# Routed experts in passes of two blocks instead of four, with two input buffers, stores issued by ScalarE, and combine weights applied ahead of the second product

## The chip, the cores and the metric

The kernel runs on one core of a Trainium2 chip. Its time is device microseconds (us); a measurement of this kernel is the median of some runs. The engines are TensorE (PE, with its weight loads PEld), VectorE (DVE), ScalarE (ACT), GpSimd (POOL) and SyncE (SP). Each has a sequencer of its own, which reads that engine's instructions in order, executes branches, register loads and waits itself, and hands the rest to the engine; in the rows its instructions stand under PEldq, SPq and so on.

## The reference

Eight sequences of 256 tokens of width 512 pass through cross attention and then through a mixture of experts.

```python
x = x + xattn(layernorm(x), ctx)                     # top 54 of 256 scores kept
h = layernorm(x).reshape(-1, 512)                    # 2048 tokens
scores = softmax(h @ gate_w.T)                       # 16 experts
topk_w, topk_ids = top_k(scores, 6); topk_w /= topk_w.sum(-1)
for e in range(16):
    g, u = split(h @ w13[e].T)                       # 2 x 352
    out += combine[:, e, None] * ((silu(g) * u) @ w2[e].T)
out += swiglu(h, sw13, sw2)                          # shared expert, inner width 704
x = x + out
```

With the inputs given, the router sends 12288 (token, expert) pairs: 709, 730, 813, 514, 988, 786, 861, 803, 728, 987, 533, 573, 932, 837, 851 and 643 rows to experts 0 to 15. The kernel works on blocks of 128 rows of one expert, so these are 6, 6, 7, 5, 8, 7, 7, 7, 6, 8, 5, 5, 8, 7, 7 and 6 blocks: 105 in all.

## The kernel before

Attention, layer norms, router and half of the shared expert come first. The router's part scatters each token's normalised row, with its 16 combine weights behind it, into `sorted_dram`, sorted by expert. Then 132 blocks follow, all of the same shape: 8 of the shared expert (block numbers 0 to 7, `bridge`), the routed ones (from block 8, `group`), and 16 of the shared expert's second half (`last_blocks`, from block number `used`).

For block n, TensorE does four things in a fixed order: it transposes the input of block n+1 (L758, 4 matrix products), transposes the hidden values of block n-1 (L780, 3), forms gate and up of block n (L770, 24), and forms the second product of block n-1 (L793, 9). Around it, ScalarE and VectorE split the transposed input (L944 takes the high part, L1162 the low part), likewise the transposed hidden values; ScalarE takes the silu (L1034), VectorE multiplies it by up (L1454), and VectorE takes the finished product from PSUM, multiplied by the combine weight (L1466, `take_y`), into one of two output buffers. VectorE also keeps that weight in a column of its own, so that the input buffer can be loaded again (L1473, `keep_weight`); the column is found with a number that the sequencer loads from a table (L1470). SyncE loads the input of block n+4 once the weight of block n is kept (L553), and stores an output (L557) once it is taken.

The routed blocks are a hardware loop on each engine. One pass holds `UNROLL` = 4 blocks. Which weights a block uses is only known at run time: the TensorE sequencer loads a slot number (L822) and a count for its wait (L825) from small tables in SBUF for each block, and at the head of a pass, after the loop's branch (L911), once more the slot of the block before. Every matrix product of the block then needs a register operation, since its address hangs on that number. The last passes, from block 104 on, stand under a test `used > g * UNROLL`, and `used` is the number of blocks rounded up to whole passes:

```python
step.did(dve.tensor_scalar(used_end[:, :], slot_f[:, :], float(UNROLL),
                           float(EXPERTS - ROUTED), ALU.mult, ALU.add))
```

where `slot_f` counts the passes that begin below the number of blocks. Passes of four make 108 routed blocks of 105; the three on top are computed on rows that no token reads.

GpSimd splits each expert's weights once an old set is free (L1752 and L1754), and from the end of expert 10 on gathers results: six times 16 indirect transfers that add rows of `y_dram` to `acc` (L1796). The last gather waits until the last routed output is stored; VectorE adds block `used + t`'s product to tile t when its six gathers have landed (L1459).

## Time and profile before

| | |
|---|---|
| median of 3 runs | 1222.86 us (1221.92 to 1222.93) |
| the profiled execution's own time | 1221.69 us |
| its span, first to last instruction | 1220.1 us |
| TensorE busy | 1135.0 us (93%) |
| VectorE, ScalarE, GpSimd busy | 563.3, 324.1, 577.6 us |
| input loads of routed blocks | 108, 264 KB each |
| share of TensorE in the chain that ended last | 69% |

Busy is the time in which an engine executed something; a wait is the idle time ahead of an instruction and what ended it. The 132 blocks begin at about 300 us, the routed ones at 380 us, so most of the span is this one stage.

### The profile page before, as it was taken

The numbers are of one execution on the slowest core, as the hardware profiler recorded it, in microseconds if no ns is written. First come the engines' busy times: TensorE is split into PE (matmuls) and PEld (weight loads), VectorE is DVE, ScalarE is ACT, GpSimd is POOL, SyncE is SP. The second block draws the span as 40 slices with busy tenths as digits, with TensorE's granted clock in tenths as the row PEclk, the third lists the DMA queues.
The fourth block names the chain that finished last, engine by engine and source line by source line (L and its number), as shares of the span: only waits on it lengthen the run. The fifth ranks groups of instructions, "written<-read, shape, count | busy, mean of one in ns | idle before, by whom it ended". The sixth has DMA issues, their size and how long they took to land.

```text
span 1220.1 us, 24621 instructions
## 1 busy us (share of the span) xinstructions
PE 1135.0 (93%) x6862; PEld 1057.2 (87%) x6863; DVE 563.3 (46%) x1451; ACT 324.1 (27%) x603; POOL 577.6 (47%) x368
## 2 busy tenths in 40 slices
PE   4579989977977999999999999999999999999998
PEld 4579988866867999999999999999999998989997
DVE  5667867865562333333433333343333333333332
ACT  4434544422421222222222222222222222212221
POOL 3542356555656355144225225315588888563500
PEclk9889989978988999999999999999999999999999
DMA  7345468674884443344244243343397796794821
GB/s 294 120 178 209 145 253 311 258 295 172 296 325 161 154 150 119 115 144 158 78 150 146 82 158 125 103 149 116 125 265 201 180 267 148 167 211 100 194 78 51
DMA packets 92077, 212.04 MB, mean 174 GB/s; under 512 B 10512, under 2 KB 10512, under 8 KB 89472
## 3 DMA queue, kind: packets, MB, share of 16 engines
q1 hardware_dynamic: 65008, 127.91, 30.6%
q0 software_dynamic: 27024, 83.57, 24.8%
q8 instruction: 23, 0.38, 0.1%
q14 instruction: 22, 0.18, 0.0%
HBM read 114.30 MB, written 97.15 MB: 173 GB/s over the span
## 4 chain that ended last, share of the span: by engine, by line
PE 69%; POOL 2%; issue 1%; DMA 1%; DVE 0%; SPq 0%; ACT 0%; DVEq 0%
PE ps L770 39%; PE ps L793 21%; PE ps L758 5%; PE ps L780 3%; POOL sorted_dram L1677 2%; DMA sorted_dram<-xn_all,idx 1%; DMA arena<-sorted_dram 0%; DVE acc L1459 0%; DVE tail L1162 0%; ACT tail L944 0%; SPq L545 0%; SPq L553 0%; SPq L564 0%; SPq L565 0%; DVEq L1458 0%
## 5 line engine op out<-in xcount | busy, mean ns | idle before, releaser
L770 PE MATMUL ps<-slots,tail 128*128 (+1 forms) x3168 | 542.0, 326 | 0.0
L770 PEld LDWEIGHTS ps<-slots,tail 128*128 128x128 f32 x3168 | 507.4, 189 | 0.0
L793 PE MATMUL ps<-slots,tail 128*128 (+1 forms) x1188 | 295.1, 393 | 6.0 <-DVE tail L1162 6.0
L793 PEld LDWEIGHTS ps<-slots,tail 128*128 128x128 f32 x1188 | 220.1, 189 | 44.8 <-DVE tail L1162 7.0
L1454 DVE TENSOR_TENSOR arena<-arena,ps 128x352 f32<-128x352 f32 x132 | 68.8, 521 | 339.1 <-ACT arena L1034 339.0
L944 ACT ACTIVATE tail<-ps 128x512 fp32r<-128x512 f32 (+2 forms) x280 | 142.6, 558 | 306.9 <-PE ps L758 282.2
L1752 POOL CAST slots<-raw 128x4352 fp32r<-128x4352 f32 x16 | 62.9, 3932 | 307.4 <-PE ps L793 292.6
L1162 DVE TENSOR_TENSOR tail<-ps,tail 128x512 fp32r<-128x512 f32 (+2 forms) x280 | 167.9, 638 | 53.7 <-ACT tail L944 43.9
L1796 POOL DMA_INDIRECT acc<-y_dram,rows_y x96 | 148.8, 1550 | 68.6 <-DMA y_dram<-arena 37.8
L1034 ACT ACTIVATE arena<-ps 128x352 f32<-128x352 f32 x132 | 61.5, 466 | 419.2 <-PE ps L770 419.1
L1754 POOL TENSOR_TENSOR slots<-raw,slots 128x4352 fp32r<-128x4352 f32 x16 | 153.3, 9583 | 1.4
L1466 DVE TENSOR_SCALAR arena<-ps,weight 128x512 f32<-128x512 f32 x108 | 81.1, 751 | 130.4 <-PE ps L793 130.4
L1677 POOL DMA_INDIRECT sorted_dram<-xn_all,idx x72 | 74.2, 1031 | 44.8 <-issue 23.5
L758 PEld LDWEIGHTS ps<-ident,arena 128*128 128x128 f32 x528 | 64.9, 140 | 34.6 <-DMA arena<-sorted_dram 10.4
L758 PE MATMUL ps<-ident,arena 128*128 128x128 f32 x528 | 80.0, 274 | 15.1 <-DMA arena<-sorted_dram 9.7
L780 PE MATMUL ps<-ident,arena 128*128 128x128 f32 x396 | 65.2, 274 | 1.5 <-DVE arena L1454 1.5
L640 PE MATMUL ps<-slots 128*128 128x256 f32 x384 | 51.9, 296 | 12.3 <-DVE slots L1162 12.3
L640 PEld LDWEIGHTS ps<-slots 128*128 128x128 f32 x384 | 50.3, 204 | 13.7 <-DVE slots L1162 10.4
L678 PE MATMUL ps<-slots,tail 128*128 128x512 f32 x192 | 50.4, 423 | 9.2 <-DVE tail L1162 6.8
L678 PEld LDWEIGHTS ps<-slots,tail 128*128 128x128 f32 x192 | 39.0, 206 | 18.7 <-DVE tail L1162 7.5
L662 PE MATMUL ps<-tail,slots 128*128 128x256 f32 x192 | 34.7, 356 | 16.8 <-DVE tail L1162 16.8
L662 PEld LDWEIGHTS ps<-tail,slots 128*128 128x128 f32 x192 | 33.0, 264 | 19.4 <-DVE tail L1162 19.4
(168 smaller groups left out, 838.7 us busy)
## 6 DMA issues: line engine op xcount, KB each, us to landing
y_dram<-zeros SPq DMA_DIRECT2D x14, 2048.0 KB, 13.3
arena<-sorted_dram SPq DMA_DIRECT2D x108, 264.0 KB, 2.8
y_dram<-arena SPq DMA_DIRECT2D x108, 256.0 KB, 2.0
raw<-w POOLq DMA_DIRECT2D x14, 1408.0 KB
raw<-w POOLq DMA_DIRECT2D x28, 256.0 KB
arena<-xn_dram SPq DMA_DIRECT2D x24, 256.0 KB, 3.4
sorted_dram<-zeros SPq DMA_DIRECT2D x19, 264.0 KB, 3.2
acc<-x SPq DMA_DIRECT2D x8, 512.0 KB, 8.7
```

What stands on the lines that cost most here:

```text
L640: mm = pe.matmul(ps_qo[:, j, :], w, a, start=n == 0, stop=n == len(prods) - 1)
L678: mm = pe.matmul(ps_proj[t], o, w, start=n == 0, stop=n == len(prods) - 1)
L758: mm = pe.transpose(ps_bx[:, c, :], xb[j][:, c * P:(c + 1) * P], ident[:, :])
L770: mm = pe.matmul(bank, a[:, c, :], slots[:, bass.ds(off + at, INNER)], start=c == 0 and part == 0 and w == 0, stop=c == KC - 1 and part == 1)
L780: mm = pe.transpose(ps_ht[:, c, :], hid[:, c * P:(c + 1) * P], ident[:, :])
L793: mm = pe.matmul(ps_y[j % 2], a[:, c, :], slots[:, bass.ds(off + at, D)], start=c == 0 and part == 0 and w == 0, stop=c == HC - 1 and part ...
L944: act.activation(dst, src, ACT.Copy).then_inc(done, 1)
L1162: dve.tensor_tensor(dst, src, f32(high), ALU.subtract).then_inc(done, 1)
L1466: dve.tensor_scalar(ys[j % 2], ps_y[j % 2], weight[:, j:j + 1], None, ALU.mult).then_inc(y_taken, 1)
L1677: pool.indirect_dma_start(sorted_dram[:, :], bass.IndirectOffsetOnAxis(idx[:, 2 * b + t, k:k + 1], 0), rows_out[b % XN2S][:, t, :], None). ...
L1754: pool.tensor_tensor(slots[:, at + WSET:at + SLOT], raw[:, :], f32(slots[:, at:at + WSET]), ALU.subtract)\
L1796: pool.indirect_dma_start(acc[:, t, :], None, y_dram[:, :], bass.IndirectOffsetOnAxis(rows_y[:, t, k:k + 1], 0), compute_op=ALU.add)\
```

## The change

`UNROLL` becomes 2, and with it the number of input buffers `xb`. The distance between a block of the last stage and the store of its tile stays four, by a constant of its own, `OUT_BEHIND`. `store_y` moves from SyncE to ScalarE, between the high part of the hidden values and the silu. VectorE multiplies the hidden values by the combine weight, and takes the second product from PSUM by a plain copy; so a weight is kept a block earlier, between the low part of the hidden values and their product.

```diff
-UNROLL = 4
+UNROLL = 2
+OUT_BEHIND = 4
...
             def load_group(g):
                 for j in range(UNROLL):
-                    n = g * UNROLL + j
-                    load_sorted(n, j)
-                    store_y(n - UNROLL, j)
+                    load_sorted(g * UNROLL + j, j)
...
+            def store_y(n, j):
+                act.wait_ge(y_taken, n + 1)
+                act.dma_start(y_v[:, bass.ds(n - FIRST, 1), :].rearrange("p o n -> p (o n)"), ys[j % 2])\
+                   .then_inc(y_stored[j % 2], 16)
...
                     hidden_hi(n - 1)
+                    if j >= UNROLL - stores:
+                        store_y(n - 2, j)
                     gate_silu(n)
...
-                dve.tensor_tensor(hid[:, 0:INNER], silu, ps_u, ALU.mult).then_inc(hid_ready, 1)
+                if j is None:
+                    dve.tensor_tensor(hid[:, 0:INNER], silu, ps_u, ALU.mult).then_inc(hid_ready, 1)
+                else:
+                    dve.wait_ge(weight_kept, n - (FIRST - 1))
+                    dve.scalar_tensor_tensor(out=hid[:, 0:INNER], in0=silu, scalar=weight[:, j:j + 1], in1=ps_u,
+                                             op0=ALU.mult, op1=ALU.mult).then_inc(hid_ready, 1)
...
-                dve.wait_ge(weight_kept, n - (FIRST - 1))
-                dve.tensor_scalar(ys[j % 2], ps_y[j % 2], weight[:, j:j + 1], None, ALU.mult).then_inc(y_taken, 1)
+                dve.tensor_copy(ys[j % 2], ps_y[j % 2]).then_inc(y_taken, 1)
...
-                dve.wait_ge(y_taken, n - UNROLL + 1)
+                dve.wait_ge(hid_ready, n - 1)
...
-            def front(n, j, last=False):
+            def front(n, j, last=False, weighted=False):
                 if not last:
                     tokens_lo(n + 1, j + 1)
                 hidden_lo(n - 1)
-                hidden(n)
+                if weighted or isinstance(n, int) and n == FIRST - 1:
+                    keep_weight(n + 1, (j + 1) % UNROLL)
+                hidden(n, j % UNROLL if weighted else None)
```

First place: TensorE's instructions at the head of a pass of the routed loop. Before, the branch, three loads and then the first transposes:

```order
L911 UNCONDITIONAL_BRANCH
L911 ISA
L822 TENSOR_LOAD slot_tab
L822 ISA x3
L822 TENSOR_LOAD slot_tab
L822 ISA x2
L825 REGISTER_ALU
L825 TENSOR_LOAD ready_tab
L825 ISA x2
L751 ISA
L758 MATMUL ps<-ident,arena 128x128 x4
```

In the changed kernel the same place reads (its lines are numbered nine lower):

```order
L902 UNCONDITIONAL_BRANCH
L902 ISA
L813 TENSOR_LOAD slot_tab
L813 ISA x3
L813 TENSOR_LOAD slot_tab
L813 ISA x2
L816 REGISTER_ALU
L816 TENSOR_LOAD ready_tab
L816 ISA x2
L742 ISA
L749 MATMUL ps<-ident,arena 128x128 x4
```

The head is the same, instruction for instruction; it comes once in two blocks instead of once in four. The other blocks of a pass have two loads and no branch in both kernels.

Second place: ScalarE's first block of a pass. Before:

```order
L944 ACTIVATE tail<-ps 128x512 [waits gu_mm,bx_mm]
L1027 REGISTER_ALU [waits ht_mm]
L944 ACTIVATE tail<-ps 128x384 [waits down_mm]
L1031 REGISTER_ALU
L1034 ACTIVATE arena<-ps 128x352 [waits hid_ready,gu_mm]
```

And in the changed kernel:

```order
L935 ACTIVATE tail<-ps 128x512 [waits gu_mm,bx_mm]
L1018 REGISTER_ALU [waits ht_mm]
L935 ACTIVATE tail<-ps 128x384 [waits down_mm]
L1029 ISA [waits y_taken]
L1029 DMA y_dram<-arena 128x512
L1022 REGISTER_ALU
L1025 ACTIVATE arena<-ps 128x352 [waits hid_ready,gu_mm]
```

The store, with its wait for VectorE's take, stands between the two high parts and the silu.

Third place: VectorE's block. Before, the weight is kept behind the take:

```order
L1162 TENSOR_TENSOR tail<-ps,tail 128x512 [waits bx_hi]
L1162 TENSOR_TENSOR tail<-ps,tail 128x384 [waits ht_hi]
L1454 TENSOR_TENSOR arena<-arena,ps 128x352 [waits ht_mm,silu_ready]
L1464 REGISTER_ALU [waits down_mm]
L1465 REGISTER_ALU [waits y_stored0]
L1466 TENSOR_SCALAR arena<-ps,weight 128x512 [waits weight_kept]
L1470 ISA
L1470 TENSOR_LOAD ready_tab
L1470 ISA x2
L1472 REGISTER_ALU [waits bx_hi]
L1473 ISA [waits y_taken]
L1473 COPY weight<-arena 128x1
```

In the changed kernel it stands ahead of the hidden product:

```order
L1164 TENSOR_TENSOR tail<-ps,tail 128x512 [waits bx_hi]
L1164 TENSOR_TENSOR tail<-ps,tail 128x384 [waits ht_hi]
L1476 ISA
L1476 TENSOR_LOAD ready_tab
L1476 ISA x2
L1479 ISA [waits hid_ready,bx_hi]
L1479 COPY weight<-arena 128x1
L1459 REGISTER_ALU [waits ht_mm,silu_ready]
L1460 SCALAR_TENSOR_TENSOR arena<-arena,weight,ps 128x352 [waits weight_kept]
L1471 ISA [waits down_mm]
L1472 COPY arena<-ps 128x512 [waits y_stored1]
```

The copy of the weight and its register load now lie in the stretch in which VectorE waits for the silu, and the take is followed at once by the next block's low part.

## Rows read from the trace of the kernel before

**Rows 1.** The chain that ended last, in order of time: start us, us, what.

```profile
381.72 3.84 PE ps L770 x24
...
907.87 3.84 PE ps L770 x24
...
1107.39 3.84 PE ps L770 x24
```

**Rows 2.** What PE waited for: us in total, times, longest.

```profile
PE ps L758 <- issue: 5.0, 7, 1.6
```

**Rows 3.** The same chain at two heads of passes.

```profile
913.76 0.68 issue
914.44 0.63 PE ps L758 x4
```

```profile
1078.16 1.62 issue
1079.78 0.63 PE ps L758 x4
```

**Rows 4.** Table loads (L822), 380 to 885 us, then 885 to 1104 us: ns min/median/max.

```profile
L822 PEldq TENSOR_LOAD <-slot_tab x95: 297/303/398, 384.3 to 884.8; - x95
```

```profile
L822 PEldq TENSOR_LOAD <-slot_tab x39: 297/487/1120, 884.8 to 1096.6; - x39
```

**Rows 5.** TensorE sequencer's last wait before three transposes (last two figures: its start).

```profile
L756 PEldq EVENT_SEMAPHORE  x1: 51/51/51, 646.6 to 646.6; - x1
```

```profile
L756 PEldq EVENT_SEMAPHORE  x1: 51/51/51, 652.7 to 652.7; - x1
```

```profile
L756 PEldq EVENT_SEMAPHORE  x1: 51/51/51, 995.3 to 995.3; - x1
```

**Rows 6.** TensorE's transposes behind those waits, in order of time.

```profile
647.20 0.60 PE L758 MATMUL ps<-ident,arena 128*128 128x128 f32 x4
```

```profile
653.86 0.38 PE L758 MATMUL ps<-ident,arena 128*128 128x128 f32 x2
```

```profile
995.42 0.63 PE L758 MATMUL ps<-ident,arena 128*128 128x128 f32 x4 [0.27 <-issue]
```

**Rows 7.** GpSimd's splits at the ends of experts 0 and 10.

```profile
427.82 3.82 POOL L1752 CAST slots<-raw 128x4352 fp32r<-128x4352 f32 x1 [18.97 <-PE ps L793]
...
867.30 3.81 POOL L1752 CAST slots<-raw 128x4352 fp32r<-128x4352 f32 x1 [17.22 <-PE ps L793]
```

**Rows 8.** One block in order of time, other engines.

```profile
602.07 0.15 DVE L1473 COPY weight<-arena 128x1 f32 x1 [0.32 <-ACT tail L944]
602.18 1.16 DVE L1162 TENSOR_TENSOR tail<-ps,tail 128x512 fp32r<-128x512 f32 x2
603.69 0.34 SPq L553 DMA_DIRECT2D arena<-sorted_dram  x1
...
605.38 0.47 ACT L1034 ACTIVATE arena<-ps 128x352 f32<-128x352 f32 x1 [3.18 <-PE ps L770]
605.88 0.52 DVE L1454 TENSOR_TENSOR arena<-arena,ps 128x352 f32<-128x352 f32 x1 [2.54 <-ACT arena L1034]
...
607.68 0.49 PE L780 MATMUL ps<-ident,arena 128*128 128x128 f32 x3
...
613.90 0.60 PE L758 MATMUL ps<-ident,arena 128*128 128x128 f32 x4
```

**Rows 9.** VectorE's products of three operands (L1238): ns min/median/max.

```profile
L1238 DVE SCALAR_TENSOR_TENSOR acc<-ps,rinv,acc x16: 740/751/752, 73.3 to 300.1; 128x512 f32<-128x512 f32 x16
```

**Rows 10.** Input loads (L553) between 885 and 1100 us.

```profile
DMA to landing us min/median/max: 2.6/5.4/8.1
```

**Rows 11.** The last routed block's store and the first shared tile, in order of time.

```profile
1108.65 1.16 DVE L1162 TENSOR_TENSOR tail<-ps,tail 128x512 fp32r<-128x512 f32 x2 [0.71 <-issue]
...
1113.76 0.98 ACT L944 ACTIVATE tail<-ps 128x512 fp32r<-128x512 f32 x2 [2.02 <-PE ps L758]
...
1114.44 0.35 SPq L557 DMA_DIRECT2D y_dram<-arena  x1
...
1117.83 1.55 POOL L1796 DMA_INDIRECT acc<-y_dram,rows_y  x1 [26.38 <-DMA y_dram<-arena]
...
1122.62 0.69 DVE L1459 TENSOR_TENSOR acc<-ps,acc 128x512 f32<-128x512 f32 x1 [3.68 <-DMA acc<-y_dram,rows_y]
...
1124.43 1.92 PEld L793 LDWEIGHTS ps<-slots,tail 128*128 128x128 f32 x9 [0.16 <-DVE tail L1162]
```

More of the change, by code:

```diff
@@ L527, in _ @@
             sp.wait_ge(probs_ready, TILES)
-            load_block(2, xn2_v, INSIDE * TPB + 2, 2, free=False)
-            load_block(3, xn2_v, INSIDE * TPB + 3, 3, free=False)
+            load_block(2, xn2_v, INSIDE * TPB + 2, 0)
+            load_block(3, xn2_v, INSIDE * TPB + 3, 1)
             iteration(BATCH + 1)
@@ L532, in _ @@
                 sp.wait_ge(xn2_stored[s], 16 * len(range(s, BATCH, XN2S)))
-            for n in range(UNROLL, FIRST):
+            for n in range(4, FIRST):
                 load_block(n, xn2_v, INSIDE * TPB + n, n % UNROLL)
@@ L567, in _, with load_group @@
                     load_sorted(g * UNROLL + j, j, first=True)
-            def load_and_store(g):
+            def load_group(g):
                 for j in range(UNROLL):
-                    n = g * UNROLL + j
-                    load_sorted(n, j)
-                    store_y(n - UNROLL, j)
+                    load_sorted(g * UNROLL + j, j)
             with sp.Fori(FIRST_ROUTED + 1, FIRST_SPARE) as g:
-                load_and_store(g)
+                load_group(g)
             used = load_used(sp)
@@ L579, in _ @@
                 with sp.If(used > g * UNROLL):
-                    load_and_store(g)
-            for j in range(UNROLL):
-                n, m = used + j, used + (j - UNROLL)
-                sp.wait_ge(weight_kept, used + (j - (UNROLL + FIRST - 1)))
-                load_block(n, xn2_v, j, j, free=False)
-                store_y(m, j)
-            with sp.Fori(1, TILES // UNROLL) as g:
+                    load_group(g)
+            for t in range(OUT_BEHIND):
+                load_block(used + t, xn2_v, t, t % UNROLL)
+            with sp.Fori(OUT_BEHIND // UNROLL, TILES // UNROLL) as g:
                 for j in range(UNROLL):
@@ L589, in _ @@
                     load_block(used + t, xn2_v, t, j)
-                    sp.wait_ge(y_taken, used + (t + (1 - UNROLL)))
-                    sp.dma_start(out_v[:, t - UNROLL, :], acc[:, t - UNROLL, :]).then_inc(out_stored, 16)
-            for t in range(TILES - UNROLL, TILES):
+                    sp.wait_ge(y_taken, used + (t + (1 - OUT_BEHIND)))
+                    sp.dma_start(out_v[:, t - OUT_BEHIND, :], acc[:, t - OUT_BEHIND, :]).then_inc(out_stored, 16)
+            for t in range(TILES - OUT_BEHIND, TILES):
                 sp.wait_ge(y_taken, used + (t + 1))
@@ L896, in _ @@
             transpose_x2(BATCH - 1, 1)
-            block_transpose(2, 2)
+            block_transpose(2, 0)
             gate_up(1, 1, 0)
@@ L1114, in _, with group @@
                 iteration(i)
-            def group(g, start=0, last=False, base=0):
+            def group(g, start=0, last=False, base=0, stores=UNROLL):
                 for j in range(start, UNROLL):
@@ L1140, in _ @@
                     next_hi_piece(n - 3)
-            with act.Fori(FIRST_ROUTED, FIRST_SPARE) as g:
+            act.wait_ge(y_filled, 16 * 2 * FILLS)
+            with act.Fori(FIRST_ROUTED, FIRST_ROUTED + 1) as g:
+                group(g, stores=0)
+            with act.Fori(FIRST_ROUTED + 1, FIRST_SPARE) as g:
                 group(g)
@@ L1147, in _ @@
                     group(g)
-            with act.Fori(0, TILES // UNROLL - 1) as g:
-                group(g, base=used)
-            group(TILES // UNROLL - 1, last=True, base=used)
+            group(0, base=used)
+            with act.Fori(1, TILES // UNROLL - 1) as g:
+                group(g, base=used, stores=0)
+            group(TILES // UNROLL - 1, last=True, base=used, stores=0)
             hidden_hi(used + (TILES - 1))
@@ L1448, in hidden_lo, with hidden @@
                 lo(htl, ps_ht, hth, ht_hi, n + 1, ht_lo)
-            def hidden(n):
+            def hidden(n, j=None):
                 dve.wait_ge(silu_ready, n + 1)
@@ L1600, in _ @@
             dve.wait_ge(xn2_stored[XN2S - 1], 16 * LAST_USES)
-            for j in range(UNROLL):
+            for j in range(4):
                 n = first * UNROLL + j
-                front(n, j)
+                front(n, j, weighted=True)
                 if j == 0:
@@ L1606, in _ @@
                 else:
-                    take_y(n - 1, j - 1, None if j < 3 else 16)
-                keep_weight(n, j)
+                    take_y(n - 1, (j - 1) % UNROLL, None if j < 3 else 16)
             def routed_group(g):
@@ L1612, in routed_group @@
                     n = g * UNROLL + j
-                    front(n, j)
+                    front(n, j, weighted=True)
                     m = (j - 1) % UNROLL
-                    done = (g - first) * 2 + (m // 2 if j else m // 2 - 2)
+                    done = (g - first) * (UNROLL // 2) + (m // 2 if j else m // 2 - UNROLL // 2)
                     take_y(n - 1, m, done * 16)
-                    keep_weight(n, j)
-            with dve.Fori(first + 1, FIRST_SPARE) as g:
+            with dve.Fori(first + 2, FIRST_SPARE) as g:
                 routed_group(g)
```

6 lines of the change are left out of this document (1 added, 5 removed).

## The prediction, made before the changed kernel ran

> **What bounds the kernel now.** I read the chain that ended last, in order of time, first: from 380 us on it is nothing but TensorE. The gate and up products of block 8 begin at 381.72 us and those of block 87 at 907.87 us [rows 1]: 79 blocks in 526.15 us, 6.66 us each, with nothing between them. So in this stretch a block less is worth 6.66 us, and what VectorE, ScalarE or SyncE do costs nothing unless it makes TensorE late.
>
> From 907.87 us to 1107.39 us [rows 1] lie 29 blocks: 29 x 6.66 = 193.1 us, and it takes 199.5, so 6.4 us are lost. The table of waits names them: seven waits "for issue" ahead of the input's transposes, 5.0 us together, the longest 1.6 [rows 2] (the rest is the overlap of neighbouring products, which is lost with each). "Issue" means that no engine and no transfer was late. Two of them show where they lie [rows 3]: ahead of the first transpose behind a loop branch. What is late there is TensorE's own sequencer. At a head it has the branch and three table loads to do, in other blocks two loads. Such a load takes 303 ns in the median until 885 us, and 487 ns, up to 1120, from then on, when GpSimd's gathers run [rows 4]. How far ahead the sequencer is shows in its last wait before a transpose against the transpose's start [rows 5, 6]: at a quiet head 646.6 against 647.20, 0.6 us ahead; a block later 652.7 against 653.86, 1.2 us; at a stalled head 995.3 against 995.42, 0.1 us, which is the least there can be. So a quiet head has about 0.5 us in hand, and slow loads take it.
>
> **The change, part by part.**
>
> *Fewer blocks.* Passes of four make 108 routed blocks out of 105, passes of two make 106. The count comes from the router's rows; the trace bears it out as far as it can: GpSimd's splits start at the ends of experts, and from the end of expert 0 (427.82 us) to that of expert 10 (867.30 us) [rows 7] lie 439.5 us, 66.0 blocks, the sum 6+7+5+8+7+7+7+6+8+5 that the rows give. The last expert then has nine blocks before and seven after. Two blocks less: 2 x 6.66 = -13.3 us. Nothing else takes their place: GpSimd waited 26.4 us for the last stored output [rows 11], and would still wait 13.
>
> *More heads.* 27 passes become 53, each with the head of before. In the quiet stretch (until 885 us) there are some 40 heads. The sequencer reaches a head now with one block of recovery behind it instead of three. It gained 0.6 us in the first block after a head (0.6 to 1.2 us [rows 5, 6]); a head costs it about 1.2 us more than another block (branch and load), so it will be some 0.3 us ahead instead of 0.6, still above 0.1. I take nothing for these heads. Bounds: nothing, or 0.1 us each, 4 us in all, if it drifts down to the floor.
>
> In the busy stretch, heads 88 to 112, seven lay before and 13 lie after. Of the 6.4 us, 0.9 belongs to block 105, where one load took 1.12 us; the rest is 0.8 us a head. 13 heads at 0.8 and the 0.9 make 11.3 us. The margin is 0.25 us thinner, which makes it more, but slow loads come by spells and there are two blocks fewer; I leave it at 11, that is +4.6 us. Bounds: with half as many of the new heads in a busy spell +2.4; with the thinner margin at each of 13 heads, 0.25 x 13 more, +7.9.
>
> A rule of the Trainium skill speaks against this part: "DMA: Bandwidth & Descriptors", section "Latency and other measured facts", puts the floor of a table load at about 600 ns and says that the compiler unrolls by four to amortise it. The quiet loads here take half of that, so the row decides and not the page. By the page's figure, as an estimate, three loads would add 0.9 us to each head and the sequencer would be the bound in every pass.
>
> *The weights.* VectorE's hidden product gets a third operand. At 352 columns no row shows it; the two-operand form takes 0.52 us [rows 8] and the three-operand form at 512 columns 0.75 [rows 9], so it lies between these. It ends at 606.40 us and TensorE needs it at 607.68 [rows 8]: 1.28 us in hand against 0.23 at most. Nothing. The take becomes a copy of the same 512 columns out of PSUM; it lies behind the second product, whose bank is not needed for a block. Nothing. Keeping the weight (0.15 us and a register load of 0.3, or 1.0 when busy) moves into the 2.54 us in which VectorE waits for the silu [rows 8]. Nothing; without that cover it would cost what exceeds the 1.28 us above.
>
> *Two input buffers.* The load of block n+3 is issued once the weight of block n+1 is kept, which happens now in block n, behind the low parts: these end at 603.34 [rows 8], with load and copy about 604.1, and the issue about 604.3 against 603.69 before, for a buffer that is read at 613.90 [rows 8] in both. So 9.6 us are left where 10.2 were. Landing takes 5.4 us in the median of the busy stretch and 8.1 at most [rows 10]. Nothing, with 1.5 us in hand for the slowest.
>
> *Stores on ScalarE.* Issuing one takes 0.35 us on SyncE [rows 11]. ScalarE has 3.18 us of waiting ahead of the silu [rows 8], and the take that it waits for is done by then (VectorE's low parts, which follow the take, begin at 602.18). Behind the waiting store stand only the silu and its product. Nothing per block. At the end it counts: the last routed store was issued at 1114.44, straight behind the take; ScalarE reaches it only when its two high parts are done, at 1114.74 (1113.76 and 0.98 [rows 11]), and issues at about 1114.9. The last gather, which waits for this store, then starts 0.5 us later; VectorE waited for it already (3.68 us), and TensorE had just begun to wait for VectorE (0.16 us) [rows 11]. So +0.5 us, once. Bounds: 0.3 and 1.2.
>
> *The end of the loop.* At most one pass was skipped, now three are. VectorE stood 0.71 us "for issue" behind one [rows 11]; two more may cost it 1.5 us, of which its removed load and copy give back about half a microsecond and its slack most of the rest. I take +0.2 us; bounds 0 and 1.5.
>
> *The start.* With two buffers SyncE waits for transposes before it loads blocks 3 to 7, so its zero fills come some 4 us later; the first routed block waits for the scatters until 368 us, longer than that. Nothing.
>
> Sum: -13.3 + 4.6 + 0.5 + 0.2 = -8.0 us. Against the profiled execution's own 1221.7 us (span 1220.1) that is 1213.7; the median of the runs is 1.2 us above that execution, so I forecast 1214.9 us.
>
> **The rivals.**
>
> *Heads cost nothing more* (the busy spells fall on other blocks, or the loads are slow only together): -12.5 us, 1210.4. For it speaks that one of the seven busy heads lost nothing; against it that three loads must be lucky thirteen times. Chance 0.10.
>
> *The quiet heads lose too*: the sequencer drifts down to its floor and the 40 quiet heads lose 0.1 us each, and the busy ones more: -8.0 + 4 + 2 = -2 us, 1221. Chance 0.10.
>
> *Slower: the sequencer becomes the bound.* If a head costs 0.5 us in all 53 passes, 26 us are lost against the 13.3 gained: +13, 1236. It decides from 0.23 us a head (12.6 us over 53) on. Longer table loads would do it, which is the mechanism behind the skill's rule above; against it stands that the 20 quiet heads before lose nothing at all with three loads each. Chance 0.04.
>
> *The rounding gives nothing*: were the kernel's own count 107 or 108, both kernels would run 108 blocks and only the heads were left: +5.3 us, 1228. The routed rows of expert 3 (514) and expert 15 (643) lie two and three rows above a limit, so a few changed choices would lower the count, which does no harm. Chance 0.02.
>
> *A load comes late*: with 1.5 us in hand for the slowest load, some busy loads of 9 us or more would stop TensorE; a few of 1 us each give 1218. Chance 0.04.
>
> The forecast itself has 0.70, with a range of its own of 1212 to 1217.5.
>
> **How the numbers follow.** About 0.2% (2.4 us) is what a measurement of this kernel can tell from no change. Faster by more than that: the forecast, cheap heads, late loads, and a third of the case of quiet losses, 0.88. Within it: the rest of that case, 0.06. Slower: the sequencer as the bound, no gain by rounding, 0.06. The range for 8 in 10 goes from 1210, which takes in the cheap heads, to 1220, which takes in the late loads and the bounds of the terms; it leaves out the quiet losses, the slower case and the rounding, 0.16.
>
> **What the changed kernel's profile would show.** 106 input loads and 130 blocks; block spacing still 6.66 us until about 885 us, which shows the quiet heads free; "issue" waits ahead of the input's transposes, ten or more and some 8 to 9 us together, at heads of passes; no wait of TensorE for an input load but the first; the last expert seven blocks long and GpSimd's wait before the last gather near 13 us. The forecast is wrong if the spacing at quiet heads is above 6.66 us, if the loads are waited for, or if the busy heads add less than 2 us.

## The result: 15 us faster, more than forecast, and the profile after

| | before | after |
|---|---|---|
| median (range, runs) | 1222.39 us (1221.05 to 1222.93, 4) | 1206.46 us (1203.98 to 1208.37, 4) |
| span of the profiled execution | 1220.1 us | 1202.2 us |
| blocks, routed blocks | 132, 108 | 130, 106 |

The ratio is 0.9874, 95% interval 0.9856 to 0.9893: 1.26% of 1222.4, or 15.4 us. Measured again beside other kernels it came to 0.9876 (0.9861 to 0.9892). The forecast was 1214.9 us with a range from 1210 to 1220: the sign was right, the size was not, and the time lies outside the range.

Line numbers of the changed kernel are nine lower for TensorE (transposes L749, gate and up L761, second product L784, slot loads L813); `take_y` copies at L1472, the weighted hidden product is L1460, ScalarE's store L1029. The chain of the changed kernel at the places of [rows 1]: start us, us, what.

```profile
379.73 3.84 PE ps L761 x24
...
905.87 3.84 PE ps L761 x24
...
1089.22 3.84 PE ps L761 x24
```

From the first to the second lie 79 blocks in 526.14 us, 6.66 us each, as before: the quiet heads cost nothing. From the second to the third, the first shared block, lie 27 blocks: 27 x 6.66 = 179.82, and it takes 183.35. So 3.5 us are lost where [rows 1] gave 6.4 and the forecast 11. The table of waits shows it too (us in total, times, longest):

```profile
PE ps L749 <- DMA arena<-sorted_dram: 11.6, 1, 11.6
...
PE ps L749 <- issue: 2.1, 5, 0.7
```

Five waits for "issue", 2.1 us together, against seven and 5.0 in [rows 2], although there are twice as many heads. The first line is the first routed block, the only one that TensorE waited for. The table loads are as slow as before, in the quiet and in the busy stretch (ns min/median/max):

```profile
L813 PEldq TENSOR_LOAD <-slot_tab x114: 295/302/311, 382.3 to 882.8; - x114
```

```profile
L813 PEldq TENSOR_LOAD <-slot_tab x44: 296/444/1232, 882.8 to 1077.9; - x44
```

So neither fewer heads nor faster loads explain it. Two other things do. One is where the new heads lie: slow loads come back at much the same blocks from profile to profile, and three of the six new heads of the stretch (90, 98 and 110, of 90, 94, 98, 102, 106 and 110) lie between them. Their two slot loads each, then those of block 112, an old head:

```profile
L813 PEldq TENSOR_LOAD <-slot_tab x2: 296/298/301, 922.9 to 923.6; - x2
```

```profile
L813 PEldq TENSOR_LOAD <-slot_tab x2: 303/332/362, 976.3 to 977.1; - x2
```

```profile
L813 PEldq TENSOR_LOAD <-slot_tab x2: 296/297/298, 1057.9 to 1058.7; - x2
```

```profile
L813 PEldq TENSOR_LOAD <-slot_tab x2: 544/694/845, 1071.2 to 1072.3; - x2
```

At blocks 90 and 110 the slot loads took 296 to 302 ns in both profiles of each kernel as well as in those of experiments 2 and 7 (`m_keepfirst`). By the spacing of the gate and up products the six new heads lost 0.7 us together here and 1.1 in the repeat of experiment 1; the seven old ones lost 5.4 and 4.0 us in the two profiles of the kernel before, and 2.3 and 3.2 in those of the changed one.

The other is how far ahead TensorE's sequencer is, which concerns all heads. Its wait before two neighbouring transposes (the last figures are the starts of the first and the second), and the transposes:

```profile
L747 PEldq EVENT_SEMAPHORE  x2: 51/51/51, 623.5 to 631.2; - x2
```

```profile
625.23 0.60 PE L749 MATMUL ps<-ident,arena 128*128 128x128 f32 x4
...
631.88 0.60 PE L749 MATMUL ps<-ident,arena 128*128 128x128 f32 x4
```

At the head it is 631.88 - 631.2 = 0.7 us ahead, in the block before 625.23 - 623.5 = 1.7. In [rows 5, 6] it was 0.6 at a head and 1.2 in the block behind it; for a head with only one block behind the last, the forecast took 0.3.

The 15.4 us follow from the ratio (the medians themselves differ by 15.9); the two profiled executions differ by 17.9. By their rows: 2.0 ahead of block 8 (381.72 against 379.73), 13.3 for two blocks, 2.9 in the busy stretch, and 0.3 given back at the end. The first is within the scatter of single executions (experiment 1).

The end of the routed blocks, as [rows 11], in order of time:

```profile
1095.26 0.69 DVE L1472 COPY arena<-ps 128x512 f32<-128x512 f32 x1 [1.14 <-PE ps L784]
```

```profile
1095.59 0.98 ACT L935 ACTIVATE tail<-ps 128x512 fp32r<-128x512 f32 x2 [2.03 <-PE ps L749]
...
1095.73 0.35 SPq L517 DMA_DIRECT2D arena<-xn_dram  x1
1096.12 0.34 ACTq L1029 DMA_DIRECT2D y_dram<-arena  x1
```

```profile
1100.09 1.55 POOL L1802 DMA_INDIRECT acc<-y_dram,rows_y  x1 [12.84 <-DMA y_dram<-arena]
```

```profile
1106.63 2.33 PE L784 MATMUL ps<-slots,tail 128*128 128x512 f32 x9 [0.25 <-DVE tail L1164]
```

Counted from the gate and up products of the first shared block (1107.39 before, 1089.22 now), the last routed store is issued at 6.90 us instead of 7.05, the last gather starts at 10.87 us instead of 10.44 and TensorE's second product at 17.41 instead of 17.04: 0.4 us later (0.8 in the repeat of experiment 1, at 17.86).

### The profile page after: what moved, and what is told of

Its sections match the earlier page's. It is cut to its first block, busy times and chain, and to the rows that moved or that the text cites. A ratio compares the mean times of both kernels' runs of the same rounds, so it can differ in the third digit from the quotient of the medians.

```text
span 1202.2 us, 24627 instructions
## 1 busy us (share of the span) xinstructions
PE 1119.6 (93%) x6782; PEld 1042.7 (87%) x6783; DVE 562.2 (47%) x1442; ACT 320.9 (27%) x597; POOL 577.1 (48%) x368
## 4 chain that ended last, share of the span: by engine, by line
PE 68%; POOL 2%; DMA 2%; issue 1%; DVE 0%; SPq 0%; ACT 0%; DVEq 0%; ACTq 0%; POOLq 0%
PE ps L761 39%; PE ps L784 21%; PE ps L749 5%; PE ps L771 3%; POOL sorted_dram L1683 2%; DMA sorted_dram<-xn_all,idx 1%; DMA acc<-y_dram,rows_y 0%; DMA y_dram<-arena 0%; DMA arena<-sorted_dram 0%; DVE tail L1164 0%; DVE acc L1466 0%; DVE arena L1472 0%; ACT tail L935 0%; SPq L546 0%; ACTq L1029 0%
## 5 line engine op out<-in xcount | busy, mean ns | idle before, releaser
L761 PE MATMUL ps<-slots,tail 128*128 (+1 forms) x3120 | 533.6, 326 | 0.0
L761 PEld LDWEIGHTS ps<-slots,tail 128*128 128x128 f32 x3120 | 499.5, 189 | 0.0
L784 PE MATMUL ps<-slots,tail 128*128 (+1 forms) x1170 | 290.5, 393 | 6.2 <-DVE tail L1164 6.2
L784 PEld LDWEIGHTS ps<-slots,tail 128*128 128x128 f32 x1170 | 216.8, 189 | 44.6 <-DVE tail L1164 6.8
L1460 DVE SCALAR_TENSOR_TENSOR arena<-arena,weight,ps 128x352 f32<-128x352 f32 x106 | 61.5, 580 | 268.7 <-ACT arena L1025 268.7
L1472 DVE COPY arena<-ps 128x512 f32<-128x512 f32 x106 | 73.4, 692 | 104.9 <-PE ps L784 104.9
L749 PEld LDWEIGHTS ps<-ident,arena 128*128 128x128 f32 x520 | 63.5, 139 | 33.0 <-DMA arena<-sorted_dram 12.3
L749 PE MATMUL ps<-ident,arena 128*128 128x128 f32 x520 | 78.6, 274 | 13.8 <-DMA arena<-sorted_dram 11.6
L669 PEld LDWEIGHTS ps<-slots,tail 128*128 128x128 f32 x192 | 37.8, 200 | 18.4 <-DVE tail L1164 7.7
```

The lines of the kernel that those rows point to most:

```text
L669: mm = pe.matmul(ps_proj[t], o, w, start=n == 0, stop=n == len(prods) - 1)
L749: mm = pe.transpose(ps_bx[:, c, :], xb[j][:, c * P:(c + 1) * P], ident[:, :])
L761: mm = pe.matmul(bank, a[:, c, :], slots[:, bass.ds(off + at, INNER)], start=c == 0 and part == 0 and w == 0, stop=c == KC - 1 and part == 1)
L784: mm = pe.matmul(ps_y[j % 2], a[:, c, :], slots[:, bass.ds(off + at, D)], start=c == 0 and part == 0 and w == 0, stop=c == HC - 1 and part ...
L1472: dve.tensor_copy(ys[j % 2], ps_y[j % 2]).then_inc(y_taken, 1)
```

## The experiments

Each kernel was timed in five rounds beside the kernel before. "Lost" means, from the chain's rows of gate and up products, the time beyond 6.66 us a block: in the quiet stretch (block 8 to 87) and in the busy one (block 87 to the first shared block).

### 1. Both kernels again: how much single executions tell

> The changed kernel once more, unaltered, for its spread and a second profile. If the gain is the two blocks and nothing else (13.3 us), the ratio to the kernel before is near 0.989 and the busy stretch behind block 88 loses between 3 and 7 us, as luck has it. If there is a second steady gain of 2 to 3 us, the ratio is 0.987 again and the second profile loses about 3.5 us in that stretch as the first did.

The changed kernel took 1206.07 us (1204.0 to 1212.62), ratio 0.9876. Its chain:

```profile
386.69 3.84 PE ps L761 x24
...
912.82 3.84 PE ps L761 x24
...
1097.39 3.84 PE ps L761 x24
```

Busy stretch: 184.57 - 179.82 = 4.8 us lost. Block 8 began 7 us later than in the first execution, all of it from the stages ahead of the blocks.

> The kernel before, unchanged, for a second profile of it: what its busy stretch loses (6.4 us in the first profile) and when the block behind the first routed one begins (380.8 us) in another execution. If these differ between executions by 1 to 2 us and by some microseconds, as those of the changed kernel do (3.5 and 4.7; 378.8 and 385.8), single profiles do not tell such differences; ratio 1.000.

The kernel before took 1221.19 us, ratio 0.9995 (0.9982 to 1.0009). Its chain:

```profile
908.27 3.84 PE ps L770 x24
...
1106.21 3.84 PE ps L770 x24
```

29 blocks in 197.94 us: 4.8 lost, against 6.4 in the first execution. So single profiles place the busy loss to 1 or 2 us, and the start to several.

### 2. Is it the two blocks?

The changed kernel, with the routed blocks rounded up to a multiple of four as before, in passes of two:

```diff
-step.did(dve.tensor_scalar(used_end[:, :], slot_f[:, :], float(UNROLL),
+step.did(dve.tensor_scalar(used_end[:, :], slot_f[:, :], 4.0,
```

with `slot_f` summed over multiples of four, and the 19 zero fills of before.

> The changed kernel with the number of blocks rounded up to a multiple of four again: 108 routed blocks in passes of two. The two blocks account for the gain: it runs 13.3 us longer than the changed kernel, 1219 to 1220 us, within 3 us of the kernel before. Rival (the shorter passes, the early weights or the stores on ScalarE are worth several us of themselves): it stays 4 us or more below the kernel before. Rival (the doubled heads cost what was predicted, 4.6 us, and something else pays for it): its busy stretch loses 9 us or more.

1221.26 us (1219.38 to 1225.91), ratio 1.0012 (1.0000 to 1.0025). Against the changed kernel that is 15 us, a little more than 13.3 for the two blocks, and the whole net gain hangs on it: all other parts together cost 0.1% (0 to 0.25%), 1.5 us, where the forecast's rival of a rounding that gives nothing had +5.3. The busy stretch (905.64 to 1104.53 us, 29 blocks) lost 5.8 us, not the 9 of the last rival. That all other parts cost so little is a balance of two of them, as experiment 3 shows.

### 3. Passes of four with the other parts: early weights, and both

`UNROLL` = 4 and four buffers, with the early weights and ScalarE's stores:

> Passes of four and four input buffers as before, 108 blocks, with the other two parts of the change: weights applied ahead of the second product and stores issued by ScalarE. If these two parts are worth nothing, 1222 us, within 1.5 us of the kernel before, and the busy stretch loses about 6 us. If they are what made the busy heads cheaper (fewer register loads of SyncE and VectorE in the way), it is 2 to 4 us faster than before, with a loss in the busy stretch of 3 us or less.

1218.48 us (1216.47 to 1220.87), ratio 0.9982 (0.9973 to 0.9991). The same without ScalarE's stores (SyncE issues them, as before), so that of the change only the early weights are left:

```diff
+            def store_y(m, j):
+                sp.wait_ge(y_taken, m + 1)
+                sp.dma_start(y_v[:, bass.ds(m - FIRST, 1), :].rearrange("p o n -> p (o n)"), ys[j % 2])\
+                  .then_inc(y_stored[j % 2], 16)
...
                     load_sorted(g * UNROLL + j, j)
+                    store_y(g * UNROLL + (j - 4), j)
...
-                    if j in stores:
-                        store_y(n - 2, j)
```

> Passes of four with 108 routed blocks and four input buffers, stores on SyncE as before, and only the combine weights applied ahead of the second product. The same kernel with stores on ScalarE ran at a ratio of 0.998 to the kernel before, and lost 2.6 us in the busy stretch of its profile instead of 6.4. If the stores on ScalarE made the busy heads cheaper (they take a transfer queue and its issuing away from SyncE), this run is at the kernel before, 1.000, with about 6 us lost; if the earlier weights did, it is at 0.998 with about 2.6 us lost.

1219.54 us (1217.8 to 1221.08), ratio 0.9991 (0.9981 to 1.0002). Its waits:

```profile
PE ps L756 <- issue: 0.9, 4, 0.3
```

Lost in the busy stretch (910.00 to 1105.03 us): 1.9 us (2.6 with ScalarE's stores, 909.98 to 1105.71), against 4.8 and 6.4 before. So the early weights alone, which I had priced at nothing, take off most of the stalls at heads. The time moved by less than the profile's 3 to 4 us: this run's interval reaches from -0.2 to +0.02%, and block 8 began at 383.8 us in both executions, 2 us later than in those of the kernel before.

The first of these kernels (`b_u4`) and that of experiment 2 (`c_round4`) have the same 108 routed blocks, the same early weights and ScalarE's stores; they differ in the length of a pass with its buffers. So they price the doubled heads by themselves: the busy stretch lost 2.6 us with passes of four and 5.8 with passes of two, 3.2 more, with the 1 or 2 us that single profiles leave open. The ratios are 0.9982 and 1.0012, which is 3.7 us with some 2 us of uncertainty (the medians differ by 2.8), and 0.7 us of it lies behind the first shared block, where TensorE's second product starts at 17.69 us instead of 17.00. More heads do cost something; the early weights pay for it.

### 4. Stores back on SyncE in the changed kernel

The same `store_y` in passes of two.

> The changed kernel with the stores of outputs issued by SyncE again, two to four blocks behind the loads as before; passes of two, 106 blocks. If the place of the stores is worth nothing, 1206 us, the same as the changed kernel within 1.5 us, and TensorE waits about 0.5 us less at the first shared tile. If a queue of their own for the stores made loads land sooner or table loads faster, it is 2 us or more slower than the changed kernel.

1206.67 us (1204.88 to 1208.58), ratio 0.9886 (0.9869 to 0.9903): no difference from the changed kernel that the intervals tell. Its one profile lost 6.0 us in the busy stretch, 1.2 more than the repeat above and 2.5 more than the first profile of the changed kernel; one execution doesn't tell whether that is more than spread. At the end, counted from the first shared block as above, SyncE issued the last store at 6.91 us, straight ahead of its next input load and not behind it, the last gather started at 9.72 and TensorE's second product at 17.01, without a wait. In time, who issues the stores is worth nothing that was measured.

### 5. How much a head has in hand

One load more at each head of the changed kernel:

```diff
+                slot_of(g * UNROLL - 1)
                 before = static if static is not None else slot_of(g * UNROLL - 1)
```

> The changed kernel with one more load of the former block's slot number at each head of a pass (53 of them), so each head has four table loads. Theory: in the quiet stretch TensorE's sequencer reaches a head's transposes 0.66 us ahead of TensorE and regains all of it in one block; one load more with its address work takes 0.4 to 0.75 us, so the lead shrinks to the floor of 0.1 and the 40 quiet heads lose 0 to 0.2 us each, the 13 busy heads 0.4 to 0.7 each: slower by 5 to 14 us, 1211 to 1220. Rival, the recovery in one block is incomplete and the margin was larger than it seems only by queued work: then the lead drifts, each head loses the whole of the added load, 53 x 0.6 = 32 us: 1238. Rival, heads have more in hand than the last wait shows: only the busy heads lose, 3 to 5 us: 1210.

1220.48 us (1217.35 to 1225.14), ratio 0.9999: 14 us slower than the changed kernel, for 53 loads, at the upper edge of what was expected. A quiet head in it, the sequencer's wait and the transposes behind it, and the chain:

```profile
L747 PEldq EVENT_SEMAPHORE  x1: 51/51/51, 542.0 to 542.0; - x1
```

```profile
542.13 0.63 PE L749 MATMUL ps<-ident,arena 128*128 128x128 f32 x4
```

```profile
381.82 3.85 PE ps L761 x24
...
913.07 3.84 PE ps L761 x24
...
1105.80 3.85 PE ps L761 x24
```

The quiet heads are at the floor of 0.1 us and lose 531.25 - 526.14 = 5.1 us, 0.13 each over some 40. The busy stretch lost 12.9. So the margin at a head is about one load, as its 0.7 us says, and what a head loses doesn't add up from block to block: the sequencer is as far ahead at the next head as at this one. Both rivals, that it drifts (1238) and that only busy heads lose (1210), have fallen.

### 6. All loads moved behind the transposes

My first idea for a better version, in the changed kernel and in the kernel before:

```diff
-                before = static if static is not None else slot_of(g * UNROLL - 1)
+                before = None
                 for j in range(start, UNROLL):
                     n = g * UNROLL + j
-                    here = static
-                    if static is None:
-                        here = slot_of(n)
-                        sets = sets_of(n)
                     block_transpose(n + 1, (j + 1) % UNROLL)
                     hidden_transpose(n - 1)
+                    here = slot_of(n)
+                    sets = sets_of(n)
+                    pe.wait_ge(w_ready, sets)
                     gate_up(n, j, here)
+                    if before is None:
+                        before = slot_of(g * UNROLL - 1)
                     down(n - 1, j - 1, before)
```

> The changed kernel, with TensorE's loads of slot and ready numbers placed behind the two groups of transposes of their block, and the load of the former block's slot behind the gate and up products, so that ahead of a head's transposes only the branch remains. Theory: what is lost in the busy stretch (3.5 us in the profiled execution of the changed kernel, 4.7 in its repeat) is table loads that TensorE's sequencer makes ahead of the transposes at heads of passes while GpSimd's gathers slow them; then the waits for issue ahead of the transposes go, 3 to 4 us come back, and the time is about 1202 to 1203. Rival, the loop's branch itself is what is late: the waits stay and the time does not move. Second rival: the loads now stand right ahead of the 24 products, whose wait for the split input is short, and the stall only moves there: same time, with waits for issue ahead of the gate and up products instead.

1260.6 us (1259.13 to 1264.38), ratio 1.034: 54 us slower than the changed kernel, and my expectation missed by far.

> The kernel before, with the same placing of TensorE's table loads as in the run with reordered loads (passes of four, nothing else changed). Theory: its 6.4 us lost in the busy stretch are table loads ahead of the transposes at heads; 5 to 6 us come back, ratio to the kernel before about 0.995. Rival, the branch or the gathers' transfers are what costs: ratio 1.000.

1255.85 us, ratio 1.0288. Also a miss. The second rival of the first run named the place but not the price: in the changed kernel the stall moved ahead of the gate and up products, into most blocks. Its waits:

```profile
PE ps L761 <- issue: 26.9, 86, 0.9
```

One of its blocks: VectorE's hidden product, then TensorE's sequencer (the first load, the second, the wait ahead of the products), then the products:

```profile
606.43 0.58 DVE L1459 SCALAR_TENSOR_TENSOR arena<-arena,weight,ps 128x352 f32<-128x352 f32 x1 [3.00 <-ACT arena L1024]
```

```profile
L813 PEldq TENSOR_LOAD <-slot_tab x1: 312/312/312, 607.3 to 607.3; - x1
```

```profile
L816 PEldq TENSOR_LOAD <-ready_tab x1: 303/303/303, 608.0 to 608.0; - x1
```

```profile
L753 PEldq EVENT_SEMAPHORE  x1: 51/51/51, 608.7 to 608.7; - x1
```

```profile
607.70 0.60 PE L749 MATMUL ps<-ident,arena 128*128 128x128 f32 x4
608.13 0.49 PE L771 MATMUL ps<-ident,arena 128*128 128x128 f32 x3
608.92 4.10 PE L761 MATMUL ps<-slots,tail 128*128 x24 [0.29 <-issue]
```

Its 86 waits are half of the 54 us; most of the rest is that the 24 products behind such a wait take 4.10 us here instead of 3.84. The hidden product ends at 607.01. Ahead of the hidden transposes the sequencer waits for it, so the loads behind them can't start before; they take until 608.7, and the transposes that lie in hand last until 608.62. A load is hidden only by the work that is queued ahead of it since the sequencer's last wait. That sent me back to look for that last wait in the ordinary order.

### 7. Where the sequencer starts afresh: the wait for the hidden values' low part

In `down`, the sequencer waits for `ht_lo`, VectorE's second low part. In the changed kernel, one block: VectorE's low parts, the sequencer's next instruction, and the transposes of the block behind.

```profile
619.83 1.16 DVE L1164 TENSOR_TENSOR tail<-ps,tail 128x512 fp32r<-128x512 f32 x2 [0.28 <-ACT tail L935]
```

```profile
L779 PEldq ALU_OP  x2: 32/32/32, 621.0 to 634.3; - x2
```

The low parts end at 620.99, the sequencer goes on at 621.0, and the transposes begin at 625.23: 4.2 us. The same in the kernel before, in the block behind a head:

```profile
622.38 1.16 DVE L1162 TENSOR_TENSOR tail<-ps,tail 128x512 fp32r<-128x512 f32 x2 [0.34 <-issue]
```

```profile
L788 PEldq ALU_OP  x1: 32/32/32, 623.6 to 623.6; - x1
```

```profile
L756 PEldq EVENT_SEMAPHORE  x1: 51/51/51, 626.0 to 626.0; - x1
```

```profile
627.22 0.60 PE L758 MATMUL ps<-ident,arena 128*128 128x128 f32 x4
```

It goes on at 623.6, 3.6 us ahead of 627.22, and is 1.2 ahead at the transposes: half a microsecond less than in the changed kernel, since VectorE kept the weight ahead of its low parts there. So the lead is made anew in every block by VectorE. Two kernels test it. The first is the changed kernel with only the order on VectorE undone:

```diff
-                if not last:
-                    tokens_lo(n + 1, j + 1)
-                hidden_lo(n - 1)
                 if weighted or isinstance(n, int) and n == FIRST - 1:
                     keep_weight(n + 1, (j + 1) % UNROLL)
+                if not last:
+                    tokens_lo(n + 1, j + 1)
+                hidden_lo(n - 1)
                 hidden(n, j % UNROLL if weighted else None)
```

> The changed kernel with VectorE's copy of the combine weight (and its register load) placed ahead of the two low parts instead of behind them. Theory: the low part of the hidden values ends some 0.45 us later in every block, TensorE's sequencer passes its wait for it that much later, and has 0.2 instead of 0.66 us in hand at a head, 1.3 instead of 1.74 elsewhere. The quiet heads still lose nothing, the busy ones lose what those of the kernel before lose, 0.65 to 0.8 each on 14: 9 to 11 us instead of 3.5 to 4.7, and the time is 1211 to 1213. Rival: if VectorE's order has nothing to do with the sequencer's lead, nothing changes, 1206.

1212.88 us (1210.27 to 1215.04), ratio 0.9932 (0.9917 to 0.9947). The rival's 1206 has fallen: this order is worth 0.0057 of 1221, 7 us, with 2 to 3 us of uncertainty. One block of it, as above:

```profile
544.35 1.14 DVE L1164 TENSOR_TENSOR tail<-ps,tail 128x512 fp32r<-128x512 f32 x2
```

```profile
L779 PEldq ALU_OP  x1: 32/32/32, 545.5 to 545.5; - x1
```

```profile
549.13 0.60 PE L749 MATMUL ps<-ident,arena 128*128 128x128 f32 x4
```

The sequencer goes on 3.6 us ahead of the transposes instead of 4.2. The profiled execution has nine waits for "issue":

```profile
PE ps L749 <- issue: 4.3, 9, 0.9
```

Its chain (383.55, 910.29 and 1096.33 us at the same three blocks) lost 0.6 us in the quiet stretch and 6.2 in the busy one, 6.8 against 3.5 and 4.8. That is 2 to 3 us of the 7; it was one of the shorter executions (1211.02 us), and the rest is not accounted for by a row. Nor is the loss of 6.8 us the 11 of the forecast, although VectorE's order is that of before: the placing of the new heads remains.

The second puts the head's additional load ahead of that wait, where the sequencer is idle anyway:

```diff
-                before = static if static is not None else slot_of(g * UNROLL - 1)
+                before = static
...
                     gate_up(n, j, here)
+                    if before is None:
+                        before = slot_of(g * UNROLL - 1)
                     down(n - 1, j - 1, before)
```

> The changed kernel with one edit: at the head of a pass, the load of the former block's slot number stands between the gate and up products and the second product instead of ahead of the pass's first transposes. Theory: TensorE's sequencer takes a fresh start in every block at its wait for the low part of the hidden values, 4.2 us ahead of the next transposes, and stands idle for some 0.8 us ahead of that wait; the load (0.74 us with its address work) fits there for nothing, and a head then comes 1.3 to 1.4 us ahead of TensorE instead of 0.66. The quiet stretch stays at 6.66 us a block, what the busy heads lose (3.5 and 4.7 us in the two profiles of the changed kernel) shrinks to under 1.5: 1202 to 1204 us. Rival, as with all loads moved behind the transposes: whatever stands between two groups of products delays the group behind it: 53 x 0.3 = 16 us slower, 1222.

1205.13 us (1201.34 to 1206.44), ratio 0.9857 (0.9839 to 0.9875). A head's wait and transposes, the chain, and the waits:

```profile
L747 PEldq EVENT_SEMAPHORE  x1: 51/51/51, 541.0 to 541.0; - x1
```

```profile
542.41 0.60 PE L749 MATMUL ps<-ident,arena 128*128 128x128 f32 x4
```

```profile
909.64 3.84 PE ps L761 x24
...
1090.41 3.84 PE ps L761 x24
```

```profile
PE ps L749 <- issue: 0.2, 1, 0.2
```

A head has 1.4 us in hand and the busy stretch lost 180.77 - 179.82 = 0.95 us. The stalls are gone, as expected, but for 0.4 us at the first shared block, and the rival (1222) has fallen; the time is 1 us above the 1202 to 1204 expected. The time is the lowest median of all kernels here, 1 us below the changed kernel; the intervals of the two overlap, so that step is shown in the profile and not in the time.

> The kernel before (passes of four, weights applied at the take) with the same single edit. Theory: of the 6.4 us that its busy stretch lost, 4 to 5 come back: ratio 0.996 to 0.997. But with the low part of the hidden values ending 0.5 us later behind a head, other blocks keep their 1.2 us of loss. Rival: no gain (1.000), if a busy head loses for another reason than its three loads; or slower, if the load between the products delays the second.

In the kernel before, the same edit gave 1217.41 us (1214.53 to 1220.7), ratio 0.9967 (0.9956 to 0.9978). Its chain:

```profile
907.57 3.84 PE ps L770 x24
...
1100.91 3.84 PE ps L770 x24
```

193.34 us for 29 blocks: 0.2 lost instead of 4.8 and 6.4. Here time and profile agree: 0.33% is 4.0 us. So what the busy stretch lost before needed the third load at the heads: without it the slow loads alone stall nothing. That the other blocks would keep their 1.2 us was wrong in this execution.

## Why the prediction was wrong, point by point

**Fewer blocks: right.** 106 loads, 130 blocks, -13.3 us; GpSimd's wait ahead of the last gather was 12.84 us (forecast 13). Experiment 2 puts 15 us on it.

**More heads, +4.6 us: the step that failed.** The sum charged 0.8 us to each of 13 busy heads and had 11 us lost; the busy stretch lost 3.5 and 4.8 us in two executions. Against the mean of 5.6 before, heads and weights together are worth -1.4 us instead of the +4.6 of the sum (which counted from 6.4). Doubled heads alone, with all else alike, cost 3.2 us at 108 blocks (experiment 3). Two things made the price too high.

The first is the place of the new heads. I took the cost of the old heads to be the cost of any head. The slow loads come back at much the same blocks, and the six new heads lost 0.7 and 1.1 us together, not 4.8, and 1.5 where VectorE's order was that of before (`m_keepfirst`). In the low bound I had half of them outside the slow spells, and three of the six lay there.

The second is the lead. "It gained 0.6 us in the first block after a head ... so it will be some 0.3 us ahead instead of 0.6." I took the lead as a stock that the sequencer builds up over the blocks. It is made anew in every block at the wait for the low part, so one block of recovery gives as much as three: 0.7 us at a head in the changed kernel, and still no drift with a fourth load (experiment 5). And what I carried over as 0.8 us a head was read off a kernel in which VectorE kept the weight ahead of that low part. The low bound of this term was +2.4 and the rival of free heads had 0; neither allowed for a gain.

**The weights, nothing: wrong too, and what turned the sign of the first.** I followed VectorE's product to TensorE's hidden transposes and found 1.28 us in hand, which is right for TensorE. I didn't follow the moved copy to what stands behind it, the low parts, and to TensorE's sequencer, which waits for them while TensorE itself is busy. At passes of four the early weights alone took 3 to 4 us off the busy stretch (experiment 3). Undoing their order in the changed kernel gives 1212.9 us, 7 us more, of which its profile shows 2 to 3 (experiment 7). The operands themselves cost what was said: the weighted product (L1460) 0.58 us in the mean of 105, between 0.52 and 0.75.

**Two input buffers, nothing: right.** No input load but the first is waited for; landing (of the loads at L554, 885 to 1080 us) took 5.5 us in the median and 7.1 at most, against 5.4 and 8.1 before.

**Stores on ScalarE, +0.5 us once: the size was right by luck, the step was not.** I let ScalarE issue the last store when both high parts were done, half a microsecond later than SyncE. It issued at 1096.12, 0.53 us into the 0.98 us of the two, and counted from the first shared block that is 0.15 us earlier than SyncE's store before. What took longer is the store's way: from its issue to the last gather lie 3.97 us instead of 3.39. In the changed kernel SyncE issues an input load 0.39 us ahead of the store (1095.73); where that load isn't ahead of it, the gather came after 3.2 us with ScalarE issuing (`b_u4`) and after 2.8 with SyncE (experiment 4), and TensorE's second product at 17.00 and 17.01 us. So the delay of 0.4 us (0.8 in the repeat) goes with the load ahead of the store and not with the engine that issues it. That the one slows the other was not tried by itself.

**End of the loop, +0.2, and the start, nothing: not contradicted.** Ahead of the first shared block stands one wait of 0.29 us, and the block begins 0.5 and 0.4 us late in the two executions, inside the bounds and already part of the busy stretch's loss above; with two skipped passes (experiment 2) it was not late; the starts differ by more between executions of one kernel than between the kernels.

**Sum.** -13.3, about -1.4 instead of +4.6 for heads and weights together (the end of the loop in it), and +0.4 at the end give -14.3; measured were -15.4, with the interval from -13.1 to -17.6.

Of the rivals, "heads cost nothing more" came nearest (1210.4), for which I asked three loads to be lucky thirteen times; the true reasons were a wider margin at every head and new heads that in part lie between the slow spells. The sequencer as the bound did not come, and experiment 5 shows how near it is: one load more a head takes the whole gain. The floor of about 600 ns for a table load in the Trainium skill, "DMA: Bandwidth & Descriptors", section "Latency and other measured facts", differs from the rows here again (302 ns in the quiet stretch, 444 in the busy one), and the measurement decides. Another page of the Trainium skill, "Runtime: NRT & Kernel Launch", section "Instruction fetch mechanics", says that a taken branch whose target is not in the fetched window stalls on a fetch. At the quiet heads of the changed kernel no such stall shows: the lead is 1.1 us less than in other blocks, of which the additional load is about 0.7 (from 607.3 to the next at 608.0, experiment 6), and with that load moved away a head's lead is 1.4 us, 0.3 below the 1.7 of other blocks; those 0.3 are all that the branch can have cost.

## What to carry to other kernels

When the chain is all TensorE and its only waits are for "issue", treat its sequencer as an engine of its own: find the last semaphore at which it waits in each block, and who posts it. What another engine executes ahead of that post can be on the sequencer's path, however much TensorE itself has in hand, as VectorE's copy of the weight was here. A register load belongs right ahead of a wait at which the sequencer stands idle anyway, with much queued work behind it, not behind the shortest work of the block. Before a cost per head is carried to new heads, read the loads at the places where these will lie. And when a stall shrinks an average over heads, ask for the margin in each, since a cost below the margin is free and one just above it is paid at every head.

## What the runs showed of the hardware that was not expected

- A DMA issued by ScalarE goes out while its engine works. The block ahead of the last one shows it plainly, the store leaving as the second high part begins:

```profile
1089.01 0.60 ACT L935 ACTIVATE tail<-ps 128x512 fp32r<-128x512 f32 x1 [2.59 <-PE ps L749]
1089.51 0.34 ACTq L1029 DMA_DIRECT2D y_dram<-arena  x1
1089.51 0.48 ACT L935 ACTIVATE tail<-ps 128x384 fp32r<-128x384 f32 x1
```

- Table loads on TensorE's sequencer stay at 295 to 311 ns over 114 loads in the quiet stretch and reach 1232 ns from 883 us on, the stretch in which GpSimd's gathers run; the median there is 444. They are slow at much the same blocks from one execution to the next, and fast at others: 296 to 302 ns at blocks 90 and 110 in six profiles.
- Which work a load stands behind decides its price: the same loads, behind the transposes instead of ahead of them, cost 54 us over the kernel (1260.6 against 1206.5).
- The stages ahead of the routed blocks ended at times that differ by 7 us (379.73 and 386.69 us for block 8) between two executions of the same kernel. What makes them differ was not tried.
